# Feed-forward matmuls grouped into every second phase, and weight pieces loaded two ahead of the key and value stores

**Profiler page.** The page is one execution under the profiler, slowest core; times in us unless marked ns, Lnnn a source line. Parts: engine busy times, 40 slices in busy tenths (PEclk is TensorE's granted clock), DMA queues, the critical chain, the costliest instruction groups (busy, mean ns, idle before and its releaser), DMA issues.

```text
span 2464.0 us, 53906 instructions; the slowest of 8 cores (2425.3 to 2464.0 us)
## 1 busy us (share of the span) xinstructions
PE 2178.7 (88%) x19104; PEld 639.3 (26%) x19104; DVE 1396.9 (57%) x1903; ACT 2113.5 (86%) x2257; POOL 228.1 (9%) x266
## 2 busy tenths in 40 slices
PE   4677888888779999999889999999899999997597
PEld 0122222222222222222222222222222222222242
DVE  6746777777666765233286664232577663323772
ACT  3478989899889998999989998999989989998461
POOL 3400111110100000000000000000000000000200
PEclk9889999999999999999999999999999999999687
DMA  9845555554623332333323222332333322311133
GB/s 288 290 150 182 173 160 168 171 163 151 219 74 108 113 108 86 121 121 121 133 91 112 91 73 77 120 121 102 129 104 110 111 95 106 128 60 61 52 114 109
DMA packets 62129, 311.81 MB, mean 127 GB/s; under 512 B 8112, under 2 KB 12208, under 8 KB 47536
## 3 DMA queue, kind: packets, MB, share of 16 engines
q1 hardware_dynamic: 53424, 281.10, 35.0%
q0 software_dynamic: 8448, 27.27, 2.8%
HBM read 249.61 MB, written 58.72 MB: 125 GB/s over the span
## 4 chain that ended last, share of the span: by engine, by line
ACT 34%; PE 30%; DVE 15%; DMA 10%; issue 8%; SPq 1%; ACTq 1%; DVEq 0%; POOL 0%; POOLq 0%
ACT e L564 33%; PE aux L715 12%; PE sc L640 7%; DMA wl<-w_piece 7%; PE nd L674 6%; PE sm L683 3%; DVE den L373 2%; DMA xb<-x_tok 1%; DVE tc L306 1%; PE meanps L620 1%; DVE tb L306 1%; DVE ta L300 1%; DVE den L370 1%; DMA w2q<-wo 1%; DVE st L319 1%
## 5 line engine op out<-in xcount | busy, mean ns | idle before, releaser
L564 ACT ACTIVATE e<-sc 128x1024 bf16<-128x1024 f32 x2048 | 1980.9, 1022 | 152.0 <-PE sc L640 122.6
L640 PE MATMUL sc<-kb 64*128 64x512 bf16 x4096 | 810.8, 391 | 89.1 <-ACT e L564 73.1
L674 PE MATMUL nd<-e,vb 128*32 128x512 bf16 x6400 | 499.0, 389 | 7.1 <-DVE num L357 6.1
L640 PEld LDWEIGHTS sc<-kb 64*128 64x128 bf16 x4096 | 206.7, 93 | 889.6 <-issue 888.4
L683 PE MATMUL sm<-e,ones 128*32 128x512 bf16 x4096 | 406.7, 386 | 0.0
L715 PE MATMUL aux<-xq,w1t 128*128 128x512 bf16 x1024 | 301.7, 405 | 61.8 <-DVE ta L412 26.1
L715 PE MATMUL aux<-hq,w2t 128*128 128x512 bf16 x1024 | 291.1, 397 | 0.0
L430 DVE TENSOR_SCALAR ta<-aux,b2q 128x512 f32<-128x512 f32 x24 | 18.0, 749 | 315.1 <-PE aux L715 315.1
L357 DVE COPY num<-nd 128x512 f32<-128x512 f32 x32 | 22.1, 691 | 243.1 <-PE sm L683 243.1
L674 PEld LDWEIGHTS nd<-e,vb 128*32 128x32 bf16 x6400 | 97.2, 94 | 191.4 <-issue 191.4
L674 PE MATMUL nd<-e,vall 128*32 128x512 bf16 x1792 | 144.0, 399 | 0.0
(11 more groups left out here) (87 smaller groups left out, 1373.5 us busy)
## 6 DMA issues: line engine op xcount, KB each, us to landing
vb<-Vd SPq DMA_DIRECT2D x25, 2048.0 KB, 13.3
kb<-Kd SPq DMA_DIRECT2D x24, 2048.0 KB, 10.2
xb<-x_tok SPq DMA_DIRECT2D x16, 2048.0 KB, 10.9
wl<-w_piece SPq DMA_DIRECT2D x64, 512.0 KB, 4.3
w1t<-w1q SPq DMA_DIRECT2D x128, 256.0 KB, 2.7
w2t<-w2q SPq DMA_DIRECT2D x32, 1024.0 KB, 5.0
Kd<-kb SPq DMA_DIRECT2D x8, 2048.0 KB, 7.5
Vd<-vall SPq DMA_DIRECT2D x7, 2048.0 KB, 16.2
```

What stands on the lines that cost most here:

```text
L564: a.activation(t["e"][k % NE], t["sc"][k % 2], AF.Exp, bias=t["shift"], scale=1.0).then_inc(S["exp"], 1)
L640: ins = te.matmul(t["sc"][k % 2][:, h * SW:(h + 1) * SW], kb[rows, kt * 128:(kt + 1) * 128], kb[rows, s * SW:(s + 1) * SW], start=True, st ...
L674: te.matmul(t["nd"][c:c + 32, :], vb[:, kt * 128 + c:kt * 128 + c + 32], e[:, h * SW:(h + 1) * SW], start=(kt == 0), stop=(kt == NKT - 1), ...
```

**Timings so far.**

- time, median of 3 runs (lowest to highest): 2453.89 us (2449.49 to 2457.53)
- profiled execution: its time / span of the slowest core: 2465.53 us / 2464.0 us
- spans of the 8 cores: 2425.3 to 2464.0 us
- busy: TensorE, ScalarE, VectorE: 88%, 86%, 57%
- exponentials, line 564: 2048, mean 1022 ns of one, 152.0 us idle before them
- VectorE before the first step of a weight piece, line 300: idle 86.4 us, 80.2 us of it until the piece's load landed
- weight piece, issue to landing: 4.3 us median

**Reference program.**

```python
# x: (2, 8192, 1024) f32, 16 heads of 64
def attn(x):
    xh = x.reshape(B, T, 16, 64)
    xc = xh - jnp.mean(xh, axis=1, keepdims=True)
    corr = softmax(einsum('bthd,bThd->bhtT', xc, xc))
    return einsum('bhtT,bThd->bthd', corr, xh).reshape(B, T, D)
def ffn(x, w1, b1, w2, b2):          # w1 (4096, 1024), w2 (1024, 4096)
    h = relu(q11(einsum('bsd,hd->bsh', q4(x), q4(w1)) + q4(b1)))
    y = q11(einsum('bsh,dh->bsd', q4(h), q4(w2)) + q4(b2))
    return where(keep, y / 0.8, 0)
x = x + attn(layernorm(x))
x = x + ffn(layernorm(x), w1, b1, w2, b2)
```

**Modification.** The feed-forward's matmuls of a stage are put into every second phase of the same stretch, four or five at once, where before each phase had two or three; the second part begins one phase later. In stage 0 the loads of the first two weight pieces are issued before the first store, and each pair then issues the loads two pieces further on, so that the loads of a pair's first two pieces stand ahead of that pair's stores in the queue.

```diff
 def ffn_schedule():
     first = [(u, k) for u in range(NU1) for k in range(D // 128)]
     second = [(NU1 + u, k) for u in range(NU2) for k in range(HF // 128)]
     at = [[] for _ in range(NP * NPH)]
-    for part, lo, hi in ((first, 26, 138), (second, 141, 252)):
+    for part, lo, hi in ((first, 26, 138), (second, 142, 252)):
         for i, x in enumerate(part):
-            at[lo + i * (hi - lo) // len(part)].append(x)
+            at[lo + i * ((hi - lo) // 2) // len(part) * 2].append(x)
     return at
...
     sp.wait_ge(S["s_v7"], 16 * NG)
+    for j in range(2):
+        load_wpiece(j)
     for s in range(NS):
         for p in range(NP):
...
             if s == 0:
-                for j in range(8):
-                    load_wpiece(p * 8 + j)
+                for j in range(p * 8 + 2, min(p * 8 + 10, 64)):
+                    load_wpiece(j)
                 continue
```

**Effect.** Change in run time: +0.74%.

The changed kernel takes 2471.45 us (median; 2468.22 to 2478.4) where the kernel before takes 2454.76 us on the same chip: a ratio of 1.0074, 95% interval 1.0046 to 1.0103, so 11 to 25 us slower. The forecast was 2479 us.

A forecast was written before the change was run, and what follows sets the result against it. TensorE was taken to set the pace in stages 1 to 3. 2454 us less 40 in stage 0 plus 65 in stages 1 to 3 gave 2479 us, 8 times in 10 between 2440 and 2510.

The forecast's parts named there:

- 40 us saved in stage 0: Stage 0: weight-piece loads issued earlier remove most of VectorE's 80.2 us and ScalarE's 59.6 us of waits; 40 us saved.
- 65 us lost in stages 1 to 3: Stages 1 to 3: 0.21 us more in about 333 couples of phases, 70 us, less perhaps 5 us of shortened waits.
- 4.23 and 4.02: Stages 1 to 3: two phases take 4.23 us after the change, with TensorE waiting 0.32, and 4.02 us before.
- most of this goes, not all: Stage 0: VectorE stays busy for most of a pair and its third piece still meets the stores; 40 us saved.
- The smaller term: Stages 1 to 3: a slower TensorE shortens some waits for VectorE, perhaps 5 us.
- The forecast's other side: Stages 0 to 3: strongest way to a faster kernel, 2454 - 60 + 35 = 2429 us; faster by over 0.3%: chance 0.20.
- the burst's cost: Stages 1 to 3: grouped matmuls cost 70 us; in the faster case half hides in existing waits, leaving 35 us.

**Why the prediction was right.**

The forecast was 25 us slower, as the sum of 40 us saved in stage 0 and 65 us lost in stages 1 to 3; measured were 17 us slower. Both mechanisms were there, with nearly these sizes: the loads moved alone made the kernel 46 us faster, the grouping alone 65 us slower.

**The main cause: an empty phase still costs a full round.** With the feed-forward's matmuls grouped alone and the old order of loads, the kernel took 2519.8 us against 2454.5, 65 us more; the forecast of this term was 65. On the slower cores some of it is a late start of stage 1, which the moved loads take away; in stages 1 to 3 the full change took 58 us more than the loads alone, in the mean of the cores. TensorE sets the pace in stages 1 to 3, and in total it has no more to do than before. But a phase left without feed-forward matmuls, an empty one, still has to wait for the round from scores to exponential and back to the buffer of the scores. There are two such buffers: from a score matmul to its exponential it is 0.54 us, and from there to the next use of the buffer 1.17 to 1.19 us, so such a phase takes 1.72 us even when TensorE has work for only 1.41. Taking the matmuls out of a phase shortens it by no more than this allows, while putting them into the next one lengthens that by 0.215 us each (2.16, 2.38 and 2.59 us with three, four and five). Two phases take 4.22 us in the median where they took 4.01; the forecast had 4.23 and 4.02. With one of each four or five matmuls moved back into the empty phase, that phase took the same 1.73 us with a matmul in it, two phases took 4.01 us again, and the kernel 2425 us, 16 us over the loads alone (14 by the spans of single executions); with six to eight matmuls in every third phase it took 2540 us, 131 more than with two or three in each. The granted clock is not the cause: from 680 to 2200 us it was 0.98 or 0.99 on every core, before, after the change and with either part alone. On the 0.215 us the Trainium skill ("TensorE: Matmul & The Clock Gate", section "Wait — 56ns, not 53.3ns?") agrees: it gives 215.7 ns from start to start for 512 columns at 2.4 GHz.

**The time saved in stage 0.** The forecast said that the first piece of each pair waits behind 4 MB of stores, that the centring of keys comes late with it, and that loading it earlier saves 40 us. With the loads moved alone the kernel took 2408.6 us against 2454.5, 46 us less. Stage 0 went from 505.6 to 526.4 us, depending on the core, to 482 to 487 on all of them. Before, on the slowest core, the first two pieces of every pair took 16.3 to 21.9 us from issue to landing, where 4.3 is the median of all; after the change the longest took 11.6 and only three of the 64 over 8 us. The Trainium skill ("DMA: Bandwidth & Descriptors", section "Queues, rings and completion order") says that each DMA engine takes the descriptors of one ring in order; stores and loads come from SyncE's one queue here, and this trace agrees: a load issued at 343.0 us, behind a store of values issued at 341.5, landed at 361.3, 3.7 us after that store.

**Where the size was off.** The forecast counted 40 us for the loads, and 46 were measured. Its step "most of this goes, not all: VectorE is busy for most of a pair, and its third piece still meets the stores" left nearly 20 of the 59.6 us of ScalarE's waits standing. Left were 16.3 us, of which 8.3 lie ahead of the first exponential; VectorE's waits for pieces fell from 80.2 us to 6.6, a single wait, so the third piece hardly ever cost VectorE time. The 59.6 us, read up to 680 us, also hold some 7 us of the start of stage 1, where TensorE waited 6.1 us for VectorE; with the loads alone stage 1 took 530.8 to 533.7 us, before 533.6 to 538.8. The core that was slowest before gained 42 us in stage 0 (526.4 to 484.0). In the mean of the cores it was 31 us; the forecast was read from the slowest one, which sets the time.

**The smaller term.** For waits that a slower TensorE shortens in stages 1 to 3 the sum had 5 us. By the medians of the phases the three stages grew by 70 us, as forecast; what phases take over their medians fell, in a stage, from 23 us with the loads alone to 19 after the change, some 11 us in the three.

**The forecast's other side** was that all of the 59.6 us of stage 0 goes and half of the burst's cost hides in waits that these stages have anyway. Of the first, 43 us went; of the second, 11 of 70 us, not half.

**Why the profiled executions show so little of it.** In the profiled execution before, the cores ended between 2425 and 2464 us, and the slowest one had lost 42 us more in stage 0 and 14 us more in the last feed-forward than after the change; after it all end within 7 us of each other. So the longest span grew by only 3 us, 2464.0 to 2466.7, where the medians differ by 17. The loads evened out the cores, and the grouping then made all of them 55 us longer.

**What to carry to other kernels.**

When two engines hand buffers to and fro, work out the shortest round (producer, consumer, hand-over, divided by the buffers; here 1.72 us for a phase of two tiles) before moving filler work: a step that has less work than this doesn't become shorter, so filler belongs evenly into all steps, at least up to that length. Small loads that an engine waits for are issued ahead of large stores on the same queue; the buffers for it may be there already, as here. And a change of two parts that moves the time little is to be taken apart: here the loads alone give 46 us, and the grouping takes back more than that.

**What the runs showed of the hardware.**

On the slowest core before the change, the granted clock of TensorE fell behind a stall of stage 0. Windows of 12 us (busy us of TensorE, its weight loads, VectorE, ScalarE, GpSimd, then granted clock, DMA share and GB/s):

```profile
354.00:366.00 12.00, 9.36 (x104) 2.98 (x96) 4.15 (x4) 11.38 (x13) 2.28 (x3) 1.00 0.52 135
366.00:378.00 12.00, 8.78 (x76) 2.57 (x76) 10.19 (x11) 7.60 (x8) 1.66 (x3) 0.82 0.49 137
378.00:390.00 12.00, 11.11 (x110) 3.46 (x108) 11.08 (x11) 10.80 (x12) 1.08 (x2) 0.90 0.52 134
390.00:402.00 12.00, 11.02 (x124) 3.64 (x122) 10.91 (x13) 12.00 (x14) 1.08 (x2) 1.00 0.44 149
```

After the change the windows from 342 to 414 us all read 1.00. Over stage 0 (137 to 650 us) the granted clock was 0.95 to 0.97 on six cores before, 0.85 and 0.87 on two, and 0.98 to 1.00 on all after the change; a share between the levels of 1.2 and 2.4 GHz is a stretch at both. On one of the two, ScalarE waited only 45.8 us for scores in stage 0, as against 59.6 on the slowest core, yet its stage 0 was as long, 525.6 us, at 0.85. The waits of ScalarE alone don't account for that; the lower clock is the difference that the rows show, and no run here isolates it. It was not in the forecast's sum.

On two cores the last feed-forward took 197.1 us before, on the other six 183 us; from 2300 to 2400 us the two ran at 0.76 and 0.78, five of the six at 0.97 to 1.00 and one at 0.91. One of the two was the slowest core of that execution. What lowered their clock there is open: with the grouping alone, whose stage 0 was as long, the last feed-forward took 183.1 to 185.6 us on all cores.
